# Scoring in passes of one and a half chunks, in an attention kernel with a gated feed-forward

## The diff under test

The halves are grouped in units of two and one in turn. A unit is one exponential, of 2048 or 1024 columns. The three slots are one PSUM tensor, and the ring is nine halves instead of three chunks. TensorE scores a pass (as a rule one unit of one half and one of two), then weighs all chunks whose exponentials belong to units two or more before the last that is scored: one or two chunks in turn. The side unit stands ahead of the first chunk of a pass and behind the second. A unit's slots are waited for as a whole.

```diff
-WARM = (34, 6, 6, 10, 18)
+WARM = (34, 6, 6, 18)
+REST_STEPS = 10
-RING = 3
+RING = 9
+SCORE_SLOTS = 3
+PROJECT_AT = 4
-SIDE_SLOTS = [t for t in range(CHUNKS) if t < CH or t % CH >= 5][:CHECK + 1]
+SIDE_SLOTS = [t for t in range(CHUNKS) if 2 <= t % CH <= CH - 2 and (t < CH or t % CH != PROJECT_AT)][:CHECK + 1]
+def score_units():
+    sizes = ([2, 1] * 10 + [2], [1] + [2, 1] * 10 + [1])
...
+def passes():
+    batches, batch = [[0]], []
+    for k in range(1, len(UNITS)):
+        batch.append(k)
+        if UNITS[k][1] == 2 or k + 1 == len(UNITS) or (len(batch) == 2 and UNITS[batch[0]][1] == 1):
+            batches.append(batch)
+            batch = []
+    order, t = [], 0
+    for batch in batches:
+        last = t
+        while last < CHUNKS and UNIT_OF[2 * last + 1] <= batch[-1] - 2:
+            last += 1
+        order.append((batch, list(range(t, last))))
+        t = last
...
+                act.wait_ge(scored, again * len(UNITS) + k + 1)
+                slot, place = first % SCORE_SLOTS, first % RING
+                act.activation(ring[:, place:place + size, :].rearrange("p s n -> p (s n)"),
+                               scores_ps[:, slot * 2 * QT:(slot + size) * 2 * QT], ACT.Exp,
...
+            def score_unit(again, k):
+                first, size = UNITS[k]
+                if LAST_UNIT_OF_SLOT_BEFORE[k] is not None:
+                    pe.wait_ge(exped, again * len(UNITS) + LAST_UNIT_OF_SLOT_BEFORE[k] + 1)
...
+                for i, (batch, chunks) in enumerate(PASSES):
+                    for k in batch:
+                        score_unit(again, k)
+                    if i == 0 and not again:
+                        pe.wait_ge(own_diag_ready, 1)
+                        head_tops(0, 1, top0_ps).then_inc(tops_in_psum, 1)
...
+                    for t in chunks:
+                        first = t == chunks[0]
+                        if first:
+                            side_of(again, t)
+                        weigh(again, t)
+                        if not first:
+                            side_of(again, t)
```

More of the change, by code:

```diff
@@ L46 @@
 CHECK = FC2 + EH * FC
-SIDE_SLOTS = [t for t in range(CHUNKS) if t < CH or t % CH >= 5][:CHECK + 1]
+PROJECT_AT = 4
+SIDE_SLOTS = [t for t in range(CHUNKS) if 2 <= t % CH <= CH - 2 and (t < CH or t % CH != PROJECT_AT)][:CHECK + 1]
+def score_units():
+    sizes = ([2, 1] * 10 + [2], [1] + [2, 1] * 10 + [1])
+    units, half = [], 0
+    for g in range(GROUPS):
+        for size in sizes[g % 2]:
+            units.append((half, size))
+            half += size
+    return units
+UNITS = score_units()
+UNIT_OF = {first + i: k for k, (first, size) in enumerate(UNITS) for i in range(size)}
+LAST_UNIT_OF_SLOT_BEFORE = [max([UNIT_OF[n - SCORE_SLOTS] for n in range(first, first + size) if n >= SCORE_SLOTS], default=None)
+                            for first, size in UNITS]
+def passes():
[12 more added lines that the diff above has]
+        t = last
+    order.append(([], list(range(t, CHUNKS))))
+    return order
+PASSES = passes()
+SCORED_BEFORE = {t: max(k for batch, _ in PASSES[:i + 1] for k in batch) for i, (_, chunks) in enumerate(PASSES) for t in chunks}
+for first, size in UNITS:
+    assert first % RING + size <= RING and first % SCORE_SLOTS + size <= SCORE_SLOTS
+for n in range(RING, 2 * CHUNKS):
+    assert SCORED_BEFORE[(n - RING) // 2] < UNIT_OF[n]
 def build_program():
@@ L78, in build_program @@
             w_lo = early.enter_context(nc.sbuf_tensor("w_lo", [P, FC * EMB], F32R))
+            key_rows = early.enter_context(nc.sbuf_tensor("key_rows", [P, CH, 2 * COPIES, 2, HD], F32R))
+            query_rows = early.enter_context(nc.sbuf_tensor("query_rows", [P, CH, 2, 2, HD], F32R))
             w1_int = early.enter_context(nc.sbuf_tensor("w1_int", [P, EH * F], I32))
             w2_int = early.enter_context(nc.sbuf_tensor("w2_int", [P, FC * EMB], I32))
-            key_rows = early.enter_context(nc.sbuf_tensor("key_rows", [P, CH, 2 * COPIES, 2, HD], F32R))
-            query_rows = early.enter_context(nc.sbuf_tensor("query_rows", [P, CH, 2, 2, HD], F32R))
-        ring = sb("ring", [P, RING, CH * P])
+            q0_hi = early.enter_context(nc.sbuf_tensor("q0_hi", [P, CH, HD], F32R))
+            q0_lo = early.enter_context(nc.sbuf_tensor("q0_lo", [P, CH, HD], F32R))
+            q_cols = early.enter_context(nc.sbuf_tensor("q_cols", [P, LATER, EH, P], F32))
+            own_diag = early.enter_context(nc.sbuf_tensor("own_diag", [P, LATER, P], F32))
+        ring = sb("ring", [P, RING, 2 * QT])
         y_hi = sb("y_hi", [P, FC, ROWS], F32R)
@@ L160, in build_program @@
         s2_c = column(EH * FC)
-        PA, PB, PC, PD = [ctx.enter_context(nc.psum_tensor(f"pair{i}", [P, 2 * QT], F32)) for i in range(4)]
-        score_ps = [PA, PB, PC]
-        acc_ps = [PD[:, 0:QT], PD[:, QT:2 * QT]]
+        scores_ps = ctx.enter_context(nc.psum_tensor("scores", [P, SCORE_SLOTS * 2 * QT], F32))
+        accs_ps = ctx.enter_context(nc.psum_tensor("accs", [P, 2 * QT], F32))
+        score_ps = [scores_ps[:, i * 2 * QT:(i + 1) * 2 * QT] for i in range(SCORE_SLOTS)]
+        acc_ps = [accs_ps[:, 0:QT], accs_ps[:, QT:2 * QT]]
+        bank = [scores_ps[:, i * QT:(i + 1) * QT] for i in range(2 * SCORE_SLOTS)]
         x_loaded = [sem(f"x_loaded{g}") for g in range(GROUPS)]
@@ L273, in s_place @@
         def s_place(g, h):
[L275 to L285, removed]
+            return acc_ps[g % 2][:, h * P:(h + 1) * P] if g < GROUPS - 1 else bank[h][:, 0:P]
+        query_bank = [bank[4], acc_ps[0]]
+        key_bank = [bank[5], acc_ps[1], acc_ps[0], acc_ps[1]]
+        x0_ps, q0_ps, top0_ps = bank[0][:, 0:EH * P], bank[1][:, 0:EMB], bank[5][:, 0:P]
         @block.sync
@@ L389, in _ @@
                 square(g)
+            round_weights(0)
             for h in range(EH):
@@ L471, in exp_u, with exponential @@
                 act.activation(gate_den[:, h, :], gate_den[:, h, :], ACT.Exp, scale=-1.0).then_inc(exp_u_ready, 1)
-            def exponentials(again, t):
-                g, c = divmod(t, CH)
-                if not again and c == 0:
+            def exponential(again, k):
+                first, size = UNITS[k]
+                g = first // (2 * CH)
+                if not again and first % (2 * CH) == 0:
                     act.wait_ge(shift_ready, min(g, 1) + 1)
[L478 to L485, removed]
+                act.wait_ge(scored, again * len(UNITS) + k + 1)
+                slot, place = first % SCORE_SLOTS, first % RING
+                act.activation(ring[:, place:place + size, :].rearrange("p s n -> p (s n)"),
+                               scores_ps[:, slot * 2 * QT:(slot + size) * 2 * QT], ACT.Exp,
+                               bias=0.0 if again else shift[:, g:g + 1], scale=SCALE).then_inc(exped, 1)
+            for k in range(len(UNITS)):
+                exponential(0, k)
                 for f in range(FC):
-                    if t == SIDE_SLOTS[FC1 + EH * f + 1] + 1:
+                    if k == SCORED_BEFORE[SIDE_SLOTS[FC1 + EH * f + 1]] + 1:
                         tanh(0, f)
                 for h in range(EH):
-                    if t == SIDE_SLOTS[FC2 + FC * (h + 1) - 1] + 2:
+                    if k == SCORED_BEFORE[SIDE_SLOTS[FC2 + FC * (h + 1) - 1]] + 2:
                         exp_u(0, h)
@@ L498, in _ @@
                     exp_u(1, h)
-                for t in range(CHUNKS):
-                    exponentials(1, t)
+                for k in range(len(UNITS)):
+                    exponential(1, k)
         @block.vector
@@ L582, in _ @@
             rest = layer_norm(x_in, xn, PARTS[1], ln_step[1], x_loaded, xn_ready[1])
-            for _ in range(2 * LATER):
+            for _ in range(2 * LATER + REST_STEPS):
                 next(rest)
@@ L587, in _ @@
             dve.tensor_copy(q0_hi[:, :, :].rearrange("p (c h) d -> p c h d", h=EH), by_place).then_inc(q0_hi_ready, 1)
+            save_values(0, q0_ps).then_inc(values_ready, 1)
             dve.wait_ge(q0_hi_ready, 1)
@@ L715, in finish, with save_s @@
                     dve.transpose(attn_T[:, k, :], attn[:, k, :]).then_inc(attn_T_ready, 1)
+            def save_s(again, g):
+                n = group_count(again, g)
                 if g < GROUPS - 1:
@@ L757, in _ @@
                 if g and c == 0:
-                    finish(0, g - 1)
+                    normalise(0, g - 1)
                     if g == 1:
@@ L762, in _ @@
                         excesses(g - 1)
+                if g and c == PROJECT_AT:
+                    save_s(0, g - 1)
                 if t in SIDE_SLOTS:
@@ L824, in _ @@
                         gate_reciprocal(0, 1, g)
-            finish(0, GROUPS - 1)
+            normalise(0, GROUPS - 1)
+            save_s(0, GROUPS - 1)
             dve.wait_ge(wide_ready, 1)
@@ L865, in _ @@
                 for g in range(GROUPS):
-                    finish(1, g)
+                    normalise(1, g)
+                    save_s(1, g)
```

(83 more changed lines are left out.)

38 lines of the change are left out of this document (14 added, 24 removed).

## The program it belongs to

```python
q = einsum('bse,oe->bso', xn, wq) + bq
qh = q.reshape(HEADS, b, s, hd)                       # keys and values are the same
attn = softmax(einsum('hbqd,hbkd->hbqk', qh, qh) / sqrt(emb))
s = einsum('bse,oe->bso', einsum('hbqk,hbkd->hbqd', attn, qh).reshape(b, s, emb), wu) + bu
h = layernorm(xn) * gamma + beta
y = silu(h @ dequant(fc1_q) + fc1_bias)               # 256 x 1024
g = silu(xn + 0.5 * (y @ dequant(fc2_q) + fc2_bias))  # 1024 x 256
out = x + s * g
```

## The kernel as it stood

| | |
|---|---|
| time, median of 3 runs | 183.33 us (182.9 to 183.43) |
| the profiled execution: time, span | 183.6 us, 182.0 us |
| TensorE busy | 159.2 us, 87% of the span |
| ScalarE busy | 141.8 us, 78%; 133.4 of it in 128 exponentials of 1024 columns |
| VectorE, GpSimd busy | 85.5 us, 39.6 us |
| ScalarE's idle time ahead of exponentials | 19.4 us, 19.1 of it ended by scores (line 990) |
| chain of waits by engine | TensorE 67%, ScalarE 9%, VectorE 9%, issue 9% |

### One profiled run, no edit

How to read it: one execution, slowest core, us unless ns; L and a number is a source line. 1 busy time by engine, 2 the same in 40 slices (tenths; PEclk the granted TensorE clock), 3 DMA queues, 4 the chain that set the end, 5 groups by cost and what they waited for, 6 DMA issues and landing times.

```text
span 182.0 us, 3299 instructions; the slowest of 8 cores (180.1 to 182.0 us)
## 1 busy us (share of the span) xinstructions
PE 159.2 (87%) x1003; PEld 62.4 (34%) x1003; DVE 85.5 (47%) x201; ACT 141.8 (78%) x145; POOL 39.6 (22%) x52
## 2 busy tenths in 40 slices
PE   5967369998899998999999989999999799988770
PEld 5856113332233322433333324333333243222160
DVE  2647764587633470384444634533558033370060
ACT  3033805777879999899999998999999989999700
POOL 4033000352640440024333310000100000058300
PEclk9999956999999999999999999999999999999998
DMA  5895000049999999940000000000000000000201
GB/s 101 209 308 200 0 0 0 0 72 109 120 117 110 128 116 110 128 42 2 0 0 4 0 2 2 4 0 0 0 4 0 0 0 4 0 0 29 61 9 36
DMA packets 9592, 9.21 MB, mean 51 GB/s; under 512 B 1121, under 2 KB 8802, under 8 KB 9314
## 3 DMA queue, kind: packets, MB, share of 16 engines
q1 hardware_dynamic: 9570, 8.94, 34.5%
HBM read 3.70 MB, written 0.52 MB: 23 GB/s over the span
## 4 chain that ended last, share of the span: by engine, by line
PE 67%; issue 9%; ACT 9%; DVE 9%; POOL 1%; DVEq 0%; ACTq 0%; POOLq 0%
PE pair L1033 26%; PE pair L990 17%; ACT ring L481 9%; PE pair L979 6%; PE pair L878 6%; PE pair L970 5%; PE pair L1047 2%; PE pair L949 2%; DVE ln_tmp L538 2%; DVE own_diag L569 1%; DVE ln_rstd L543 1%; PE pair L944 1%; DVE length L560 1%; DVE values L554 1%; PE pair L893 1%
## 5 line engine op out<-in xcount | busy, mean ns | idle before, releaser
L481 ACT ACTIVATE ring<-pair,shift 128x1024 f32<-128x1024 f32 x128 | 133.4, 1128 | 19.4 <-PE pair L990 19.1
L1033 PE MATMUL pair<-ring,values 128*32 128x512 f32 x512 | 69.7, 616 | 5.9 <-ACT ring L481 5.9
L990 PE MATMUL pair<-queries,keys 64*128 64x512 f32 x256 | 47.6, 449 | 1.1 <-DVE keys L602 1.1
L990 PEld LDWEIGHTS pair<-queries,keys 64*128 64x128 f32 x256 | 19.9, 186 | 53.0 <-issue 52.7
L673 DVE SCALAR_TENSOR_TENSOR u<-pair,s_quarter,u 128x512 f32<-128x512 f32 x16 | 12.0, 752 | 20.2 <-PE pair L979 20.2
L1033 PEld LDWEIGHTS pair<-ring,values 128*32 128x32 f32 x512 | 10.6, 108 | 29.5 <-issue 29.4
L404 POOL TENSOR_SCALAR y_hi<-xn 128x512 fp32r<-128x512 f32 x8 | 4.9, 619 | 36.8 <-DVE xn L654 36.8
L878 PE MATMUL pair<-ident 128*128 128x128 f32 x74 | 11.3, 317 | 1.9 <-POOL ident L354 1.9
L411 POOL TENSOR_SCALAR q_sq<-q_sq 128x512 f32<-128x512 f32 x2 | 1.2, 617 | 53.7 <-ACT q_sq L471 53.7
L878 PEld LDWEIGHTS pair<-ident 128*128 128x128 f32 x74 | 10.4, 167 | 3.1 <-issue 3.0
L645 DVE SCALAR_TENSOR_TENSOR y_pre<-pair,cols,y_pre 128x512 f32<-128x512 f32 x8 | 6.0, 750 | 10.7 <-PE pair L970 10.7
(11 more groups left out here) (95 smaller groups left out, 120.3 us busy)
## 6 DMA issues: line engine op xcount, KB each, us to landing
w_int<-fc_q SPq DMA_DIRECT2D x2, 1024.0 KB, 10.4
keys<-q_hi SPq DMA_DIRECT2D x12, 128.0 KB, 6.6
keys<-q_lo SPq DMA_DIRECT2D x12, 128.0 KB, 7.8
queries<-q_hi SPq DMA_DIRECT2D x12, 64.0 KB, 6.4
queries<-q_lo SPq DMA_DIRECT2D x12, 64.0 KB, 7.9
x_in<-x_rows SPq DMA_DIRECT2D x4, 128.0 KB, 3.7
xT<-x_cols SPq DMA_DIRECT2D x1, 512.0 KB, 12.6
out_cols<-res SPq DMA_DIRECT2D x4, 128.0 KB, 1.9
```

What stands on the lines that cost most here:

```text
L481: act.activation(ring[:, t % RING, h * 2 * QT:(h + 1) * 2 * QT], score_ps[half % 3][:, :], ACT.Exp, bias=0.0 if again else shift[:, g:g + ...
L990: mm = pe.matmul(target[:, b * QT:(b + 1) * QT], keys[half, g, c, :], queries[half, g, 4 * h:4 * h + 4, :].rearrange("p c n -> p (c n)"), ...
L1033: mm = pe.matmul(acc_ps[g % 2][q * VW:(q + 1) * VW, :], values[:, g, c, :], ring[:, t % RING, q * QT:(q + 1) * QT], start=(c == 0), stop=( ...
```

## Forecast, written ahead of the run

TensorE was taken to set the pace in the loop's body, 2.31 us a chunk with a side unit, and ScalarE without one. 183.3 - 8 (start) + 9.9 (side chunks) + 1 (other chunks) = 186 us, range 174 to 192.

## Timing with the edit

Slower: a run takes 4.8% more time than it did.

| | before | after |
|---|---|---|
| time, median | 183.38 us (182.9 to 183.6) | 192.25 us (191.63 to 192.52) |
| ratio | | 1.0483, 95% interval 1.045 to 1.0516: slower |
| spans of the 8 cores | 180.1 to 182.0 us | 186.1 to 190.0 us |
| ScalarE, exponentials: busy | 133.4 us | 127.4 us |
| ScalarE, idle ahead of exponentials | 19.4 us | 32.7 us |

The account below looks back on a forecast made before the run.

Parts of the forecast that it names:

- the start: Start of the kernel: side units begin at the third chunk with four chunks scored by then, taking off 8 us.
- the body: Loop behind the start: three chunks 7.8 us against 6.93, +9.9 us, and perhaps +1 for chunks without side units.
- side chunks: Some 34 chunks with a side unit behind the start: 0.29 us more a chunk, +9.9 us.
- perhaps 1: Chunks without side units, which come every 2.00 us at ScalarE's speed: perhaps +1 us.
- The mechanism: Two-chunk pass: the pair's slots free late, TensorE needs 4.56 us, ScalarE has about 2.7 left and idles 1.8.
- three chunks at 7.8 us: Loop with side units: 6.0 + 1.8 = 7.8 us for three chunks against 6.93.
- The long exponentials: ScalarE: 1024 columns already cost 1.00 us each by overlap, so longer instructions should save almost nothing.
- The other side: TensorE's saved switches count, no idle stretches, three chunks 6.6 us instead of 7.8, ending near 173 us; faster 0.38.

## Review

### Why the prediction was right in its direction and too small in its size

**The main cause.** The passes of one and a half chunks tie TensorE and ScalarE into one loop. With three PSUM slots the pair of halves of a pass can be scored only when the exponential of the pair before has ended. In the pass that weighs two chunks TensorE then needs 4.5 us until it has scored the next single half, while ScalarE has less than 3 us of work left. The loop is 1.97 (exponential of the pair) + 0.14 (until TensorE goes on) + 0.73 (scores of the next pair) + 0.67 + 1.85 + 0.66 (side unit, two weighings, side unit) + 0.45 (scores of the single half) + 1.1 (from there to the next pair's exponential, with that of the single half between) = 7.57 us for three chunks, where three chunks took 6.93 before. With the old order and 1024 columns put back, and the new start and side units kept, the kernel took 178.81 us instead of 192.25: passes and long exponentials together cost 13.4 us. With the passes kept and only the exponentials cut back to 1024 columns it took 191.47 us, three chunks still 7.57: it is the order. With VectorE's part of the side units cut from 0.75 to 0.23 us the unit still took 7.57 us, so VectorE alone does not set it. That it is this loop, and no other trait of the order, is read from the chain of waits of that last kernel; no run had more slots.

**The steps that failed.** The prediction took 8 us off for the start, added 10.9 for the body (9.9 for side chunks and "perhaps 1" for the others), and came to 186 us. Both terms were mis-sized, in the same direction.

The start is worth 4.6 us, not 8: that is what new start, moved side units and longer ring gave alone, with the chunk order put back. The 8 us were right as a reading of one place, for at the eleventh chunk ScalarE was 8.5 us ahead. But the prediction counted this lead as kept to the end. With the chunk order put back, a lead of 7.6 us at the eleventh chunk had shrunk to 4.6 at the last exponential, so 3.0 us were handed back without any passes. Two side units fewer were done by then; at 0.32 us each (a chunk takes 2.32 us with a side unit and 2.00 without) they explain 0.6 us, and what takes the other 2.4 is not shown.

The body costs 13.4 us, not 10.9. On the slowest core it lost 16.7 us against the kernel before, and the traces divide it: 3.0 are the lead handed back (123.8 us from the eleventh chunk to the end with the chunk order put back, 120.8 before), 10.8 are the passes on cores whose granted clock stayed at 1.00 (134.6 us, against these 123.8), and 2.9 are the lower TensorE clock that this core was granted in two stretches, behind waits of the new loop, and for which the prediction had no term. The last two make up the 13.4, to 0.3 us.

**What the prediction had right, and how far by luck.** The mechanism is the one that it described: the pair's two slots come free late, and ScalarE runs dry in the two-chunk pass. It put three chunks at 7.8 us, ScalarE idle for 1.8 of them; 7.57 and 1.6 (0.31 + 1.31) were measured. That the passes at full clock cost 10.8 us, and the forecast was 10.9, is partly luck. Between the 33rd and the 49th chunk 12 side units at 0.29 us should have cost 3.5 us; the passes cost 2.0 there at full clock (38.9 us against 36.9 in the chunk order). The 4.1 us that the slowest core lost there come near the forecast only because 1.3 of them are the lower clock. In the first layer's stage they cost 7.1 (59.4 us from the eleventh to the 33rd chunk, 52.3 in the chunk order), where the 17 side units at 0.29 make 4.9. There ScalarE's tanh stand, which the prediction left out: in the chunk order ScalarE has room for them (two chunks with a tanh took 4.64 us, 2.32 each), while in the loop, of which ScalarE's exponentials are a part, they delay a pair. With tanh cut to 8 columns three chunks took 7.66 us instead of 8.09, that stage 57.7 instead of 59.4, and the kernel 189.73 us.

**The long exponentials.** The prediction said that they save ScalarE almost nothing, since two of 1024 columns in 2.12 us already overlap. They took 6.0 us off its busy time (133.4 to 127.4 us; 133.2 with the passes kept and 1024 columns). It made almost no difference, because ScalarE's idle time ahead of them rose from 19.4 to 32.7 us; 191.47 us with short and 192.25 with long ones lie within each other's spread. The Trainium skill (ScalarE: Activation LUTs, What ACT_TABLE_LOAD costs) gives about (N + 335)/1.2 ns for one with a pointer as bias, and an overlap of about 93 ns between neighbours; worked out from it, an estimate is 1.13 us for 1024 columns and 1.99 for 2048. The traces agree, with 1.13 us before and 1.97 after, and an overlap of about 0.1 us (1.11 + 1.97 us in 2.97).

**The other side**, that TensorE's saved switches between scoring and weighing count, would have ended near 173 us. TensorE did get 1.9 us of busy time back (159.2 to 157.3), but its scores waited 13.1 us for exponentials. Where the side units were spread so that TensorE hardly waited, the scores of a pass fell into two pieces of 0.43 and 0.66 us instead of one of 0.89, TensorE itself needed 7.46 us for three chunks, and the kernel took 189.88 us.

### What to carry to other kernels

Work that two engines hand each other through a small number of buffers should be cut so that each piece of the producer's other work is shorter than what the consumer still has in its buffers; an average that fits does not help if pieces of 1.7 us (side unit and one weighing) and 3.2 us (side unit, two weighings, side unit) alternate and there is no slot to even them out. A larger unit that saves one engine switches or instructions takes buffers in the same step: find the loop of waits that it closes (buffer freed, refilled, everything else in order, next use) and add it up, with every instruction in it, small ones like a tanh included. Read a lead at the end and not only where it arises: here 7.6 us at the eleventh chunk were 4.6 at the last. And test a change that has several parts in parts: here one part gained 4.6 us, and the other lost 13.4.

### What was not expected of the hardware

Two limits can lie at the same number. In the changed kernel the chain of waits names VectorE's round trip (0.76 us of work, then 0.59 to 0.65 us until TensorE goes on), yet with 0.52 us of that work gone the unit of three chunks stayed at 7.57 us. A chain shows what came last, not what would come last next.

TensorE's granted clock fell on some cores in the new waits. After, two windows of the slowest core, core 0, and the same of core 1 (us, busy us of each engine, clock, DMA):

```profile
66.00:72.00 6.00, 5.75 (x28) 1.81 (x28) 2.52 (x2) 3.40 (x4) 0.00 (x0) 0.72 1.22 111
103.00:110.00 7.00, 5.01 (x31) 1.64 (x28) 2.34 (x7) 5.44 (x5) 1.89 (x2) 0.76 0.00 0
...
66.00:72.00 6.00, 5.47 (x36) 1.71 (x32) 2.85 (x4) 5.02 (x5) 0.00 (x0) 1.00 1.21 109
103.00:110.00 7.00, 5.85 (x41) 1.91 (x41) 4.11 (x9) 7.00 (x7) 0.69 (x1) 1.00 0.00 0
```

On core 0 the granted clock fell to 0.50, the lower of the two levels of 1.2 and 2.4 GHz, for about 3 us in each of these windows, behind 1.84 us and 1.99 us in which its scores waited for ScalarE; 16 weighing matmuls that take 1.92 us at full clock took 3.08 and 2.82. Core 1 waited as long ahead of the first place, 1.85 us, and kept the full clock, so such a wait alone does not decide it; what does is not shown. The price can be read, since both cores do the same work: from the eleventh to the 33rd chunk 61.0 us against 59.4, and over the next 5.5 chunks 14.2 against 12.9, 2.9 us together. The clock is not the main cause: core 1's span of 186.1 us is still 4.1 us longer than the slowest core before (182.0 us), which was itself granted 0.68 between 20 and 30 us.
